# Second and third attention: begun in two halves of two batches, second scores in banks of their own, ended batch by batch

## The edit

In a2 and a3 the transposes, the product with Wq, the split and the spreading products are made for batches 0 and 1 first and for 2 and 3 after; the second half is spread between the first two sets of scores, and its copies to QE are all ScalarE's. The scores of batch 0's second half go to banks 6 and 7. VectorE subtracts batch 0's maxima before it reduces the next scores. At the end batches 0 and 1 are transposed, projected and added ahead of the last unit's product with v, batch 2 is projected ahead of it too, and batch 3 follows alone; the bn_stats of the next norm follow each addition. The warm products between q and its spreading go from 4 to 2, those after the transposes from 2 to 1, those around the first scores (5 and 5) and the 6 at the end go, and those at the start of m2 and m3 go from 14 to 9.

```diff
 # ScalarE
-                after("xn_ps")
-                copy(ANT[:, :, :], bank4(0), "at_xnt")
-                after("q_ps")
-                act.activation(QHL[:, 0, :], bank(1), ACT.Identity, ...)
+                for h in range(2):
+                    after("xn_ps", h + 1)
+                    copy(ANT[:, 2 * h:2 * h + 2, :], half4((0, 6)[h]), "at_xnt")
+                for h in range(2):
+                    after("q_ps", h + 1)
+                    act.activation(QHL[:, 0, 2 * N * h:2 * N * h + 2 * N], bank((1, 7)[h], 0, 2 * N), ACT.Identity, ...)
                 for k in range(0, NK, 2):
                     after("qx_ps", k + 1)
-                    copy(QE[:, k, :], bank(2 + k), "at_qe")
+                    copy(QE[:, k, 0:2 * N], bank(2 + k, 0, 2 * N), "at_qe")
+                for k in range(NK):
+                    after("qx_ps", NK + k + 1)
+                    copy(QE[:, k, 2 * N:4 * N], bank(2 + k, 2 * N, 4 * N), "at_qe")
...
-                after("ot_ps")
-                copy(ANT[:, :, :], bank4(0), "at_ot")
+                after("ot_ps", 1)
+                copy(ANT[:, 0:2, :], half4(0), "at_ot")
+                after("ot_ps", 2)
+                copy(ANT[:, 2, :], bank(2, 0, N), "at_ot")
+                after("ot_ps", 3)
+                copy(ANT[:, 3, :], bank(4, 0, N), "at_ot")
 # VectorE
-                    if b + 1 < NB:
+                    if 0 < b < NB - 1:
                         highest(b + 1, 0)
                     after("nh", b + 1)
                     dve.scalar_tensor_tensor(NMX[:, b, :], ...).then_inc(sem["at_nm"], 1)
+                    if b == 0:
+                        highest(1, 0)
...
+                after("xb")
+                after("proj_ps", 1)
+                dve.tensor_tensor(x[:, 0:2, :], half4(1), x[:, 0:2, :], ALU.add).then_inc(sem["at_done"], 1)
+                after("done", 1)
+                for b in range(2):
+                    dve.bn_stats(AST[:, b, :], x[:, b, :])
                 outputs(NB - 1)
-                after("proj_ps")
-                after("xb")
-                dve.tensor_tensor(x[:, :, :], bank4(1), x[:, :, :], ALU.add).then_inc(sem["at_done"], 1)
+                for b, k in ((2, 3), (3, 0)):
+                    after("proj_ps", b)
+                    dve.tensor_tensor(x[:, b, :], bank(k, 0, N), x[:, b, :], ALU.add).then_inc(sem["at_done"], 1)
+                    after("done", b)
+                    last = dve.bn_stats(AST[:, b, :], x[:, b, :])
+                last.then_inc(sem["mn_mv"], 1)
 # TensorE
-                turned(0, AN, "at_xn", v("at_xn", 1)).then_inc(sem["at_xn_ps"], 1)
-                warm(3, 2)
-                after("xnt")
-                mm(bank(1), ..., ANT[:, :, :], start=True, stop=True).then_inc(sem["at_q_ps"], 1)
-                warm(5, 4)
-                after("ql")
-                for k in range(NK):
-                    mm(bank(2 + k), SELX[:, SEL_QH, k, :], QHL[:, 0, :], start=True, stop=False)
-                    mm(bank(2 + k), SELX[:, SEL_QL, k, :], QHL[:, 1, :], start=False, stop=True).then_inc(sem["at_qx_ps"], 1)
+                for h in range(2):
+                    for b in (2 * h, 2 * h + 1):
+                        after("xn", b + 1)
+                        last = pe.transpose(bank((0, 6)[h], N * (b % 2), N * (b % 2) + N), AN[:, b, :], IDN)
+                    last.then_inc(sem["at_xn_ps"], 1)
+                warm(3, 1)
+                for h in range(2):
+                    after("xnt", h + 1)
+                    mm(bank((1, 7)[h], 0, 2 * N), ..., ANT[:, 2 * h:2 * h + 2, :], start=True, stop=True).then_inc(sem["at_q_ps"], 1)
+                def spread(h):
+                    after("ql", h + 1)
+                    at = slice(2 * N * h, 2 * N * h + 2 * N)
+                    for k in range(NK):
+                        mm(bank(2 + k)[:, at], SELX[:, SEL_QH, k, :], QHL[:, 0, at], start=True, stop=False)
+                        mm(bank(2 + k)[:, at], SELX[:, SEL_QL, k, :], QHL[:, 1, at], start=False, stop=True).then_inc(sem["at_qx_ps"], 1)
+                warm(5, 2)
+                spread(0)
...
                 scores(0, 0)
-                warm(2, 5)
+                spread(1)
                 scores(0, 1)
-                warm(2, 5)
...
-                for u in range(UNITS - 3, UNITS):
-                    outputs(u)
-                warm(2, 6)
-                after("on", 2 * NB)
-                flip(0, OB).then_inc(sem["at_ot_ps"], 1)
-                after("ot")
-                for b in range(NB):
-                    last = mm(bank(1, 128 * b, 128 * b + 128), ANT[:, b, :], ..., start=True, stop=True)
-                last.then_inc(sem["at_proj_ps"], 1)
+                def back(b, k, at):
+                    after("on", 2 * b + 2)
+                    return pe.transpose(bank(k, at, at + N), OB[:, b, :], IDN)
+                def project(b, k, at):
+                    return mm(bank(k, at, at + N), ANT[:, b, :], ..., start=True, stop=True)
+                back(0, 0, 0)
+                back(1, 0, N).then_inc(sem["at_ot_ps"], 1)
+                outputs(UNITS - 3)
+                outputs(UNITS - 2)
+                back(2, 2, 0).then_inc(sem["at_ot_ps"], 1)
+                after("ot", 1)
+                project(0, 1, 0)
+                project(1, 1, N).then_inc(sem["at_proj_ps"], 1)
+                after("ot", 2)
+                project(2, 3, 0).then_inc(sem["at_proj_ps"], 1)
+                outputs(UNITS - 1)
+                back(3, 4, 0).then_inc(sem["at_ot_ps"], 1)
+                after("ot", 3)
+                project(3, 0, 0).then_inc(sem["at_proj_ps"], 1)
...
 # TensorE, start of m2 and of m3
-                        warm(5, 14)
+                        warm(5, 9)
```

More of the change, by code:

```diff
@@ L84 @@
     v1_ps=1, v1_sb=1, t_ps=1, t_sb=1, s_ps=1, nm=2, p=1, pt_ps=1, pt=1, pv_ps=1, done=1)
-per("at", mv=3, rs=1, xn=NB, xn_ps=1, xnt=1, xb=1, q_ps=1, qh=1, ql=1, qx_ps=NK, qe=NK // 2, qf=NK // 2, s1_ps=NB * NJ, mx=NB * (NJ + 1),
-    mxt_ps=NB, nh=NB, nm=NB, s2_ps=UNITS, exp=2 * UNITS, etl=UNITS - LAST, etd=LAST, pv_ps=UNITS, on=2 * NB, ot_ps=1, ot=1, proj_ps=1, done=1)
+per("at", mv=3, rs=1, xn=NB, xn_ps=2, xnt=2, xb=1, q_ps=2, qh=2, ql=2, qx_ps=2 * NK, qe=NK // 2 + NK, qf=NK // 2, s1_ps=NB * NJ, mx=NB * (NJ + 1),
+    mxt_ps=NB, nh=NB, nm=NB, s2_ps=UNITS, exp=2 * UNITS, etl=UNITS - LAST, etd=LAST, pv_ps=UNITS, on=2 * NB, ot_ps=3, ot=3, proj_ps=3, done=3)
 per("mn", mv=4, rs=2, xh=NB, xh_ps=1)
@@ L379, in bank, with half4 @@
             return PS[0:rows, k, lo:hi]
+        def half4(k):
+            return PS[:, k, 0:2 * N].rearrange("p (b n) -> p b n", b=2)
         def bank4(k, n=128, rows=128):
@@ L648, in after @@
                     act.wait_ge(sem["at_" + name], v("at_" + name, k))
-                after("xn_ps")
-                copy(ANT[:, :, :], bank4(0), "at_xnt")
-                after("q_ps")
-                act.activation(QHL[:, 0, :], bank(1), ACT.Identity, bias=0.0 if stage == "a2" else vec("bq3")).then_inc(sem["at_qh"], 1)
+                for h in range(2):
[3 more added lines that the diff above has]
+                    after("q_ps", h + 1)
+                    act.activation(QHL[:, 0, 2 * N * h:2 * N * h + 2 * N], bank((1, 7)[h], 0, 2 * N), ACT.Identity,
+                                   bias=0.0 if stage == "a2" else vec("bq3")).then_inc(sem["at_qh"], 1)
                 for k in range(0, NK, 2):
                     after("qx_ps", k + 1)
-                    copy(QE[:, k, :], bank(2 + k), "at_qe")
+                    copy(QE[:, k, 0:2 * N], bank(2 + k, 0, 2 * N), "at_qe")
+                for k in range(NK):
+                    after("qx_ps", NK + k + 1)
+                    copy(QE[:, k, 2 * N:4 * N], bank(2 + k, 2 * N, 4 * N), "at_qe")
                 def lows(u):
@@ L853, in step, with stats @@
                 dve.wait_ge(chain["vector"], own[0])
-            def stats(v, fam, j, x, eps=None):
-                for b in range(NB):
-                    last = dve.bn_stats(AST[:, b, :], x[:, b, :])
-                last.then_inc(sem[f"{fam}_mv"], 1)
+            def stats(v, fam, j, x, eps=None, begun=False):
+                if not begun:
+                    for b in range(NB):
+                        last = dve.bn_stats(AST[:, b, :], x[:, b, :])
+                    last.then_inc(sem[f"{fam}_mv"], 1)
                 dve.wait_ge(sem[f"{fam}_mv"], v(f"{fam}_mv", 3 * j + 1))
@@ L1061, in attention @@
                 norm(v, "at", 0, x)
[L1063 to L1068, removed]
+                for h in range(2):
+                    after("qh", h + 1)
+                    at = slice(2 * N * h, 2 * N * h + 2 * N)
+                    if stage == "a2":
+                        dve.tensor_tensor(QHL[:, 1, at], bank((1, 7)[h], 0, 2 * N), QHL[:, 0, at], ALU.subtract).then_inc(sem["at_ql"], 1)
+                    else:
+                        dve.scalar_tensor_tensor(QHL[:, 1, at], bank((1, 7)[h], 0, 2 * N), vec("bq3"), QHL[:, 0, at], ALU.add,
```

(80 more changed lines are left out.)

## The computation

```
q = layernorm(x) @ Wq (+ bq)          # 16 heads of 8
k, v = ctx @ Wk, ctx @ Wv             # prepared ahead, 120 keys a batch
p = softmax(mask(q k^T) / sqrt(8))    # mask only in a2
x = x + (p v) @ Wo + bo
x = x + ffn(norm(x))                  # m2: 16 experts of 64 slots; m3: 8 experts, nearest centroid
```

## Baseline

| what | value |
|---|---|
| median of 3 runs | 377.31 us |
| the profiled execution, its own time | 378.41 us |
| its span in the trace (slowest core) | 376.4 us |
| spans of the 8 cores | 370.3 to 376.4 us |
| TensorE matmul busy | 312.6 us (83%) |
| VectorE busy | 212.8 us (57%) |
| ScalarE busy | 194.5 us (52%) |
| GpSimd busy | 127.0 us (34%) |
| mean granted TensorE clock of that core | 0.902 of 2.4 GHz |
| third layer's attention (a2), transposes of the normed x to the addition to x | 144.24 to 189.52 us |
| fourth layer's attention (a3), the same | 280.94 to 321.30 us |

### Its profile

One profiled execution on the slowest core, in us unless ns is written; L12 is line 12 of the kernel. 1 busy time (PEld: TensorE's weight loads), 2 busy tenths in 40 slices (PEclk: granted clock), 3 DMA queues, 4 the chain that ended last, 5 costly groups with the idle time before them and its releaser, 6 DMA issues.

```text
span 376.4 us, 5690 instructions; the slowest of 8 cores (370.3 to 376.4 us)
## 1 busy us (share of the span) xinstructions
PE 312.6 (83%) x2130; PEld 180.4 (48%) x2130; DVE 212.8 (57%) x485; ACT 194.5 (52%) x401; POOL 127.0 (34%) x133
## 2 busy tenths in 40 slices
PE   2877887787999978899787796999878797899993
PEld 2543364543344433346534645898743575433441
DVE  2699745447567774554349852333344743449982
ACT  2321226348789842167219876788712792116552
POOL 2334542340000002066025932555510490305652
PEclk9996699899899989998599998999998855869998
DMA  7991000140545600000000000000000000000000
GB/s 159 315 349 48 0 0 3 50 174 0 154 183 192 246 10 0 0 3 2 2 0 3 0 0 3 0 2 2 1 3 0 2 3 0 2 0 0 0 3 28
DMA packets 3362, 18.23 MB, mean 48 GB/s; under 512 B 639, under 2 KB 895, under 8 KB 1799
## 3 DMA queue, kind: packets, MB, share of 16 engines
q1 hardware_dynamic: 3191, 17.63, 14.3%
q10 hardware_dynamic: 144, 0.25, 0.2%
HBM read 17.61 MB, written 0.26 MB: 47 GB/s over the span
## 4 chain that ended last, share of the span: by engine, by line
PE 47%; DVE 20%; ACT 15%; DMA 7%; issue 6%; POOL 5%; POOLq 0%; SPq 0%; ACTq 0%; DVEq 0%
PE PS L1341 5%; PE PS L1345 5%; PE PS L1347 5%; PE PS L1346 5%; DMA AA<-in_split 4%; DVE MA L1087 3%; ACT MA L778 2%; DMA ROW<-in_rows 2%; PE PS L1688 2%; PE PS L1800 2%; POOL MA L465 2%; PE PS L1322 2%; PE PS L1592 1%; PE PS L1560 1%; ACT MA L705 1%
## 5 line engine op out<-in xcount | busy, mean ns | idle before, releaser
L1341 PE MATMUL PS<-SELX 128*128 128x512 f16 x134 | 39.4, 439 | 1.3 <-ACT SET L641 1.3
L495 POOL TENSOR_TENSOR MA<-MA 120x1024 f16<-120x1024 f32 x12 | 25.4, 2126 | 34.5 <-ACT MA L686 34.4
L399 POOL TENSOR_TENSOR ARS<-AVE,EXPO 128x4 f32<-128x4 f32 x8 | 8.1, 1016 | 84.6 <-DVE AVE L870 84.6
L1688 PE MATMUL PS<-MA,W 128*128 128x512 f32 x64 | 33.1, 607 | 0.0
L705 ACT ACTIVATE MA<-PS,B1P 128x512 f32<-128x512 f32 x32 | 21.9, 685 | 10.9 <-PE PS L1688 6.8
L543 POOL TENSOR_TENSOR MA<-MA 128x512 f16<-128x512 f32 x16 | 18.5, 1159 | 25.0 <-ACT MA L834 25.0
L1087 DVE TENSOR_REDUCE MA<-PS 128x4 f32<-128x480 f32 x32 | 19.6, 652 | 12.9 <-PE PS L1560 12.9
L554 ACT ACTIVATE MA<-PS 128x512 f32<-128x512 f32 (+3 forms) x29 | 14.6, 505 | 20.4 <-PE PS L1546 14.9
L554 ACT ACTIVATE ANT<-PS 128x512 f32<-128x512 f32 x9 | 5.3, 594 | 37.5 <-PE PS L1329 21.2
L1341 PEld LDWEIGHTS PS<-SELX 128*128 128x128 f16 x134 | 14.1, 111 | 19.1 <-issue 10.4
L680 ACT ACTIVATE MA<-PS 120x1024 f32<-120x1024 f32 x16 | 16.4, 1025 | 5.8 <-PE PS L1592 5.1
(11 more groups left out here) (375 smaller groups left out, 893.7 us busy)
## 6 DMA issues: line engine op xcount, KB each, us to landing
AA<-in_split SPq DMA_DIRECT2D x9, 1024.0 KB, 4.9
W<-in_w SPq DMA_DIRECT2D x2, 2048.0 KB, 19.4
MA<-in_mid SPq DMA_DIRECT2D x1, 1216.0 KB, 13.1
SELX<-in_select SPq DMA_DIRECT2D x1, 512.0 KB, 18.0
ROW<-in_rows SPq DMA_DIRECT2D x1, 449.0 KB, 8.7
EAR<-in_early SPq DMA_DIRECT2D x1, 384.0 KB, 5.8
X<-in_x SPq DMA_DIRECT2D x1, 256.0 KB, 4.6
LAT<-in_late SPq DMA_DIRECT2D x1, 256.0 KB, 16.7
```

Of the source, the lines that this page charges most:

```text
L495: pool.tensor_tensor(ETL[u % 3][0:S2], ET[u % 2][0:S2], ETH[u % 3][0:S2], ALU.subtract).then_inc(sem["at_etl"], 1)
L1341: mm(bank(k), SELX[:, SEL_QH, 0, :], SELX[:, SEL_QH, :, :], start=True, stop=True)
L1688: mm(bank((4, 0)[(e - 1) % 2]), W2[:, e - 1, c, :], HID[:, c, :], start=(c == 0), stop=(c == 3)).then_inc(sem["m1_dn_ps"], 1)
```

## A guess before measuring

Engine-to-engine chains were taken to bound both ends of each attention. Start 7 us plus end 5.8 us gave 12.8 us; allowing for part coming back, the forecast was 366.5 us, 10.8 less, range 361 to 373.5 us.

## Timing with the edit

Run time went down by 3.3%.

The changed kernel took 365.29 us, the median of 4 runs (363.23 to 366.16), against 377.69 us for the kernel before (4 runs): a ratio of 0.9669, 95% interval 0.9609 to 0.9729, so 3.3% or 12.4 us faster. In some executions the cores of one die take some per cent longer at a lower granted clock; the ratios leave such executions out, and where a profiled execution was one, only the other die's four cores are read. The profiled execution took 364.45 us with a span of 362.6 us; the cores' spans are 355.0 to 362.6 us.

A forecast was written before the change was run, and what follows sets the result against it.

The forecast's parts named there:

- an attention's ends are chains: Both ends of an attention: bound by a chain passing from engine to engine, with all four batches in every link.
- the loop between passes on what they save: Loop between the ends: ScalarE and GpSimd (a3) or TensorE (a2) full and unchanged, so an end's saving should reach the kernel's end.
- The start: Start of a2 and a3: two batches per link and separate banks for second scores save 3.5 us each, 7 us together.
- the chain itself: Attention start, copy of transposes to last copy to QE: second half hides behind shorter links, saving 3 us in a3, 2.5 in a2.
- banks of their own for the second scores: Attention start: removes VectorE's 0.47 us stand before its second reduction, about 1 us in a2 with its mask products.
- 2 us aside: Whole kernel: part of the 12.8 us sum may return in a later wait or later-rising clock, so 10.8 us was forecast.
- The end: End of both attentions: 2.3 us saved in a2 and, in a3, 4 us less 0.5 or so; together 5.8 us.
- The terms named for a3: a3's end: warm products' 1.5 us; only a quarter of projection, copy, addition and statistics stays; less 1.2 us; leaves 4 us.
- the projections of batches 0 to 2 ahead of the last unit's product: a3's end: these now stand before that product, a cost of about 1.2 us at the granted clock of 0.50.
- nine warm products that outlast the norm: Behind a3's end: nine at 0.43 us each (3.9 us) outlast the norm, taking back 0.5 us or so.
- The 1.5 us that the six old warm products were said to hold back: a3's end: six warm products hold back the transposes by some 1.5 us of their 2.72.
- its danger: Fewer warm products bring half clock: a2's loop and m2's first products stretch 10 us or more, ending at 378 us.

## Review

### Why the prediction was right

The main cause of the gain is the work done in parts at both ends of the two attentions, start and end about equally. With the changed start and the old ending the kernel gained 1.35%, with the old start and the changed ending 1.6%, with both 3.3%. The forecast was 366.5 us, the measured time 365.29.

That an attention's ends are chains in which each engine waits for the one before is right, and that the loop between passes on what they save is right for the most part. The two starts save 3.9 us (a2) and 2.2 us (a3) between the norm and the last exponential, the two ends 2.4 and 3.6 us, and nearly all of it reaches the end of the kernel: from a2's norm to the end of the span it is 11.8 us less.

The start was put at 3.5 us in either attention, 7 in all; it is 6.1. On core 2, from the norm to the first reduction, which is the chain itself, it is 2.8 us less in a2 (put at 2.5) and 2.4 in a3 (put at 3; the halves of the low part of q took 0.48 us each where 0.35 to 0.4 was expected). From the first reduction to batch 0's maxima subtracted it is 1.9 us less in a2 (5.98 to 4.09) and 0.9 in a3 (4.53 to 3.64), where the prediction priced banks of their own for the second scores, by the waits they remove, at 1 and 0.5: VectorE also subtracts these maxima ahead of the next scores now, a reordering that the sum left out. That makes 4.7 us in a2 at the first exponential and 3.3 us in a3 at batch 0's maxima; 4.1 and 2.1 are left at the last exponential. So 0.6 and 1.2 us are lost again on the way, a term that is not in the sum; the forecast set 2 us aside for it and for the clock. In a3 the first 0.4 us goes at once, as only 2.9 us of the 3.3 are left at the first exponential. ScalarE's load of the exponential's table now ends last there, seen in the changed kernel's timeline of core 2:

```profile
283.15 1.28 ACT L688 ACT_TABLE_LOAD   x1
283.17 0.35 DVE L1114 SCALAR_TENSOR_TENSOR AA<-MA,NEGL,PS 128x128 bf16<-128x128 bf16 x1 [0.79 <-ACT MA L557]
...
283.57 0.43 PE L1636 MATMUL PS<-AA,SELH 32*120 32x128 bf16 x8
284.45 1.02 ACT L688 ACTIVATE MA<-PS 120x1024 f32<-120x1024 f32 x1
```

The scores were done at 284.00 and the exponential waited until the load ended at 284.43; in the kernel before the two ended together, at 294.90 and 294.92. The Trainium skill, page "ScalarE activation tables: per-element evaluation and per-set limits", section "What a function is on this engine", puts two functions of different sets one load of 1283 ns apart; the trace has 1.28 us.

The end was put at 5.8 us, and is 6.0 by the two ends (2.4 and 3.6, put at 2.3 and 3.5). The terms named for a3 make about 3.5 us (1.5, three quarters of 2.07, three quarters of the copy's, the addition's and the statistics' 0.60, 0.69 and 0.87, less 1.2), not the 4 from which 0.5 was then taken. But a3's end and m3 together are only 2.4 us shorter (63.7 to 61.3), and with the old start and the new ending hardly at all (63.5); the forecast allowed for a part that comes back in a clock that rises later, and did not say where. The costs that were set against the end are there: the projections of batches 0 to 2 ahead of the last unit's product (priced at 1.2 us; the last outputs come 0.7 us later behind the last exponential in a3 and 0.9 in a2), and nine warm products that outlast the norm (priced at 0.5 us; in a3 on core 2 TensorE takes the first normed batch 1.21 us after VectorE began it, 0.68 before). The 1.5 us that the six old warm products were said to hold back fit a3: with those taken out of the old kernel, and 14 made 9 behind them, its end is 1.9 us shorter, a2's 0.7. But this part alone moves no time, a ratio of 0.9986.

What the prediction had as its danger, that over thirty warm products fewer (they are 48) let TensorE's clock fall in a2's loop, did not happen to the changed kernel at that place, and is nevertheless real. It was priced at 10 us or more, ending at 378 us, which is no change, so its chance is part of the 0.24 for a time within 2% and not of the 0.04 for a slower one. With the same warm products taken out of the kernel before, and nothing else, the time rose by 2.6%, 377.75 to 387.84 us, and a2's start and loop from 36.0 to 42.2 us: TensorE worked 1.55 of 4 us beside the first reductions, and was granted half its clock right behind. With only those at the two ends taken out, a2's start and loop took 36.1 us again, so it is those at the start that held the clock. In the changed kernel TensorE worked 3.33 of 4 us at that place, as the second half's spreading products and the second scores follow at once. So the halves and the own banks do two things, and the sum counted one: they shorten the chain, and they fill the gaps that the warm products had filled. With the second scores back in the shared banks and VectorE's old order, the changed kernel lost 1.5% again, and three of its eight cores had the half clock for 17 us of a2 (40.7 to 41.0 us against 32.1). The prediction gave no reason why the clock should hold here. That the sum came out within 1.2 us is, for this step, luck.

The Trainium skill, page "TensorE: Matmul & The Clock Gate", section "A second HAM failure mode: psum-queue depth-cycling", tells of a kernel in which TensorE stood idle for short times between groups of products, often enough that its clock swung between its two levels. The trace of the kernel with only its warm products out agrees: the clock swung, and ahead of its fall in a2 no gap of TensorE was longer than 1.31 us (core 2).

### What to carry to other kernels

Where a stage begins or ends in a chain over several engines, cut the data in parts first, and take warm products out only where real work takes their place: taking them out alone cost this kernel 2.6%, and with the work in parts the kernel gained 3.3% without them. Around filler that was removed, read TensorE's granted clock and its busy time in short windows, on every core: where some cores lose the clock and others keep it, the slowest sets the time. Read a stage that was made shorter together with the one behind it, as a clock that comes back later can take the gain away again. And try a start and an ending apart: here they gained 1.35 and 1.6%, and together 3.3%.

### What the runs showed of the hardware

- The granted clock fell to 0.50 behind a stretch in which TensorE had worked 2.14 and then 1.55 of 4 us, although ahead of the fall it never stood for more than 1.31 us at once. The same instructions kept the full clock on some cores and lost it on others (2.35 of 4 us busy and kept, 2.59 and lost, in one execution), so at such a load it is not the work alone that decides.
- The profile's busy time does not tell it either. In the last 3 to 4 us of a2's loop the clock fell to half on five of the eight cores of the kernel before and on six of the changed one, on core 2 of both behind windows in which TensorE was busy nearly all the time. What decides stays open here. The changed kernel, core 2:

```profile
168.00:172.00 4.00, 3.74 (x84) 2.88 (x83) 1.73 (x6) 2.96 (x5) 3.03 (x3) 1.00 0.00 0
172.00:176.00 4.00, 4.00 (x68) 2.86 (x67) 1.32 (x1) 2.87 (x4) 1.98 (x1) 0.50 0.02 4
```

- The fall can last: with only the warm products taken out, the half clock held in a2 for 17 us on core 2 and for 36 us, to the last exponential, on core 6, while TensorE was busy 3.2 to 4.0 of every 4 us nearly throughout.
- m3, with the same instructions behind its warm products, took 50.6 to 53.6 us (medians of the cores) depending on what came before it, and the difference goes with the time that its first 20 us spend at half clock, 3.9 us in the changed kernel, 10.2 both with the new ending on the old start and with warm products put back into the changed kernel. Single cores without any took 48.9 to 49.4 us. Why it falls so was not tried.
